# A state-space scan: half of the products with C on transposed states by ScalarE, and residual seams shared with GpSimd

**Profile.** The page is one execution under the profiler, slowest core; times in us unless marked ns, Lnnn a source line. Parts: engine busy times, 40 slices in busy tenths (PEclk is TensorE's granted clock), DMA queues, the critical chain, the costliest instruction groups (busy, mean ns, idle before and its releaser), DMA issues. The chain is left out here.

```text
span 2074.4 us, 43770 instructions
## 1 busy us (share of the span) xinstructions
PE 1605.9 (77%) x11660; PEld 1199.4 (58%) x11660; DVE 1648.2 (79%) x4404; ACT 1359.6 (66%) x4252; POOL 1202.1 (58%) x1684
## 2 busy tenths in 40 slices
PE   3888888881799999896999998949666665666475
PEld 2666666660466666683666666836454554554365
DVE  4887777784899999555899996557699999999644
ACT  2897888894577778544777776448755555554445
POOL 1665666661577777424677765400389999999300
PEclk9999999995899999997999999979889999899688
DMA  5100000000000000000000000000243344333001
GB/s 158 25 2 2 2 1 2 1 1 1 1 1 0 0 0 0 1 1 1 2 0 0 0 0 1 1 0 6 109 159 142 142 148 150 147 144 142 18 12 41
DMA packets 28880, 81.22 MB, mean 39 GB/s; under 512 B 6868, under 2 KB 19136, under 8 KB 20416
## 3 DMA queue, kind: packets, MB, share of 16 engines
q1 hardware_dynamic: 28736, 79.70, 10.9%
HBM read 77.07 MB, written 2.62 MB: 38 GB/s over the span
## 5 line engine op out<-in xcount | busy, mean ns | idle before, releaser
L1582 PE MATMUL ps<-Y,ident 128*128 128x256 f32 x1024 | 287.0, 438 | 169.5 <-POOL Y L1466 97.7
L761 POOL TENSOR_SCALAR w_probs<-w_probs,w_sum 128x192 f32<-128x192 f32 (+1 forms) x512 | 250.5, 508 | 189.8 <-DVE w_sum L895 188.6
L1582 PEld LDWEIGHTS ps<-Y,ident 128*128 128x128 f32 x1024 | 217.5, 220 | 235.3 <-POOL Y L1466 110.5
L1508 ACT ACTIVATE ps<-m_dt,m_A 128x255 f32 (+1 forms) x512 | 213.3, 462 | 203.4 <-DVE ps L1539 135.7
L443 POOL TENSOR_SCALAR a_probs<-a_probs,a_sum 128x256 f32<-128x256 f32 x512 | 242.0, 491 | 168.5 <-DVE a_sum L545 168.5
L1460 POOL TENSOR_TENSOR Y<-m_bcb,m_du 128x1024 f32<-128x1024 f32 x128 | 301.5, 2371 | 27.9 <-PE ps L1582 27.2
L812 ACT ACTIVATE w_probs<-w_scores,w_min 128x192 f32<-128x192 f32 (+1 forms) x512 | 212.1, 417 | 106.3 <-DVE w_min L889 105.4
L484 ACT ACTIVATE a_probs<-a_scores,a_min 128x256 f32<-128x256 f32 x512 | 253.5, 500 | 18.2 <-DVE a_min L539 18.1
L539 DVE CUSTOM_DVE_ANT_0 a_scores<-ps,a_dist 128x256 f32<-128x256 f32 x512 | 186.5, 420 | 58.0 <-PE ps L623 31.8
L751 POOL TENSOR_TENSOR w_rs<-w_qk,w_xpos 128x256 f32<-128x256 f32 x256 | 207.1, 838 | 33.0 <-DVE w_qk L865 29.9
L1539 DVE TENSOR_TENSOR_SCAN ps<-ps,Y 128x1024 f32<-128x1024 f32 x96 | 219.7, 2289 | 3.1
(11 more groups left out here) (192 smaller groups left out, 3809.5 us busy)
## 6 DMA issues: line engine op xcount, KB each, us to landing
m_bcb<-m_bc_rows SPq DMA_DIRECT2D x64, 1024.0 KB, 4.7
X<-in_x SPq DMA_DIRECT2D x4, 512.0 KB, 6.7
out_x<-X SPq DMA_DIRECT2D x8, 256.0 KB, 2.3
w_qkv<-in_wqkv SPq DMA_DIRECT2D x2, 768.0 KB, 4.5
a_copies_in<-in_copies SPq DMA_DIRECT2D x1, 1024.0 KB, 7.0
g_w<-in_w SPq DMA_DIRECT2D x2, 341.0 KB
a_rope<-in_rope SPq DMA_DIRECT2D x1, 512.0 KB, 3.8
w_wo<-in_wo SPq DMA_DIRECT2D x2, 256.0 KB, 4.8
```

The source lines that it names most:

```text
L761: e.tensor_scalar(pr, pr, SM[:, m, s, j:j + 1], 1.0, ALU.mult, ALU.mult).then_inc(S["n_ready"], 1)
L1508: e.activation(decay(k)[:, n * SEQ + 1:(n + 1) * SEQ], DT[:, ch, bass.ds(i, 1), 1:SEQ].rearrange("p a s -> p (a s)"), ACT.Exp, scale=A[:, ...
L1582: ins = e.matmul(ps[:, ABANK + m, ch * SEQ:(ch + 1) * SEQ], ident[:, :], HB[:, k % NH, n, :], start=(k == 0 and n == 0), stop=(k == NPC - ...
```

**Starting point.**

| | whole span, busy us (share) | in the scan, busy us |
|---|---|---|
| TensorE matmul | 1605.9 (77%) | 295.67 |
| VectorE | 1648.2 (79%) | 448.21 |
| ScalarE | 1359.6 (66%) | 241.22 |
| GpSimd | 1202.1 (58%) | 409.94 |

**Task.**

```python
xz = x @ W_in
xb, z = jnp.split(xz, 2, axis=-1)                # 256 channels
xb = silu(causal_conv4(xb) + conv_b)
dt_low, Bm, Cm = jnp.split(xb @ W_x, [64, 80])   # 16 states
dt = softplus(dt_low @ W_dt + b_dt)
A = -jnp.exp(A_log)
def step(h, inp):                                # over 256 positions
    dA = jnp.exp(A * dt_t[..., None])
    h = h * dA + (x_t * dt_t)[..., None] * B_t[:, None, :]
    y = jnp.einsum('bdn,bn->bd', h, C_t)
    return (h, y)
out = ((y + xb * D) * silu(z)) @ W_out
...
x = x + layernorm(state_space(layernorm(x)))
```

**Patch.** A piece becomes 2 states of both halves of the channels, of the same size. The decays, the scans and the inputs keep their number and size. In the odd pieces VectorE scans into PSUM and multiplies with C as before. In the even ones the scan stays in SBUF; TensorE transposes each state (four 128 x 128 transposes into one bank of PSUM), ScalarE copies it out with a scale that is C of the position, now a value of the partition, and TensorE transposes it back while it adds it to the sum (is_transpose into the open accumulation). GpSimd multiplies nothing with C any more. C by position comes from 64 small products with W_x at the start of the block. B and C arrive in 12 smaller DMAs a sequence (4 before). In the seams GpSimd norms groups 3 and 7 and adds groups 2 and 6, VectorE adds one group ahead of the statistics, the loops are unrolled, and the normed copy in Y is shared among three engines.

```diff
 DIN, NST, DTR, NCONV = 256, 16, 64, 4
 CH = DIN // P
...
-            stored = sem(tag + "_stored")
+            normed = [sem(f"{tag}_normed_{g}") for g in range(NT // GROUP)]
+            added = [sem(f"{tag}_added_{g}") for g in range(NT // GROUP)]
+            stat_done, y_made, stored = sem(tag + "_stat"), sem(tag + "_y"), sem(tag + "_stored")
             norm = Norm(tag)
+            NG = NT // GROUP
+            POOL_NORMS = [g for g in range(NG) if g % 4 == 3]
+            POOL_ADDS = [g for g in range(NG) if g % 4 == 2]
...
+            def add(e, g):
+                e.wait_ge(normed[g], GROUP)
+                e.tensor_tensor(group(X, g), group(X, g), group(Z, g), ALU.add).then_inc(added[g], 1)
...
+                    for g in range(NG + 1):
+                        if g < NG and g not in POOL_ADDS:
+                            add(e, g)
+                        if g and not final:
+                            e.wait_ge(added[g - 1], 1)
+                            for k in range((g - 1) * GROUP, g * GROUP):
+                                e.bn_stats(STAT[:, k, :], one(X, k)).then_inc(stat_done, 1)
...
+                        for k in range(NT):
+                            if k % 8 in (0, 2, 4, 6):
+                                e.tensor_scalar(one(Y, k), one(X, k), RSTD[:, k:k + 1], NMR[:, k:k + 1], ALU.mult, ALU.add).then_inc(y_made, 1)
...
+                    for g in range(NG):
+                        if g not in POOL_NORMS:
+                            for k in range(g * GROUP, (g + 1) * GROUP):
+                                e.activation(one(Z, k), one(Z, k), ACT.Identity, scale=RSTD[:, k:k + 1], bias=NMR[:, k:k + 1]).then_inc(normed[g], 1)
...
+                        for k in range(NT):
+                            if k % 8 in (1, 5):
+                                e.activation(one(Y, k), one(X, k), ACT.Identity, scale=RSTD[:, k:k + 1], bias=NMR[:, k:k + 1]).then_inc(y_made, 1)
...
+                @block.gpsimd
+                def _(e):
+                    e.wait_ge(norm.nmr, 1)
+                    for g in range(NG):
+                        if g in POOL_NORMS:
+                            for k in range(g * GROUP, (g + 1) * GROUP):
+                                e.tensor_scalar(one(Z, k), one(Z, k), RSTD[:, k:k + 1], NMR[:, k:k + 1], ALU.mult, ALU.add).then_inc(normed[g], 1)
+                    for g in POOL_ADDS:
+                        add(e, g)
+                    if into_y:
+                        e.wait_ge(norm.nmr, 2)
+                        for k in range(NT):
+                            if k % 8 in (3, 7):
+                                e.tensor_scalar(one(Y, k), one(X, k), RSTD[:, k:k + 1], NMR[:, k:k + 1], ALU.mult, ALU.add).then_inc(y_made, 1)
...
+                PN = 2
+                NPC, NH, NW = NST // PN, 4, 4
+                VECTOR = (1, 3, 5, 7)
+                TURNED = [k for k in range(NPC) if k not in VECTOR]
+                PAIR = [([*VECTOR] + TURNED).index(k) for k in range(NPC)]
+                NV, NA = len(VECTOR), PN * len(TURNED)
...
+                DA_BANK, H_BANK, ABANK, TBANK = 0, 4, 6, 7
+                BB = tb("m_b_rows", [P, NPC, PN, SEQ])
+                CB = tb("m_c_rows", [P, NV, PN, SEQ])
+                CT = tb("m_c_turned", [P, BATCH * TPB * NST])
+                WT = tb("m_weighed", [P, NW, TPB, DIN])
...
+                HB = Y[:, :, :].rearrange("p t d -> p (t d)").rearrange("p (k n c s) -> p k n c s", n=PN, c=CH, s=SEQ)
...
+                def left(i, k):
+                    i, k = i + k // NPC, k % NPC
+                    if k in VECTOR:
+                        return R["hc_used"], i * NV + VECTOR.index(k) + 1
+                    return R["t_psum"], i * NA + turned(k, PN - 1) + 1
...
-                            for q in range(NSH):
-                                if i:
-                                    for k in range(CH * q, CH * q + CH):
-                                        e.wait_ge(*weighed(i - 1, k))
-                                e.dma_start(BCB[:, q, :, :, :].rearrange("p a n s -> p (a n s)"),
-                                            bc_rows[i:i + 1, q * 2 * NQ * SEQ:(q + 1) * 2 * NQ * SEQ].to_broadcast([P, 2 * NQ * SEQ])).then_inc(bc_in[q], 16)
...
+                            for k in range(NPC):
+                                past(e, R["dbx_ready"], (i - 1) * NPC + k + 1)
+                                at = PAIR[k] * PN * SEQ
+                                e.dma_start(BB[:, k, :, :].rearrange("p n s -> p (n s)"), bc_rows[i:i + 1, at:at + PN * SEQ].to_broadcast([P, PN * SEQ]))\
+                                 .then_inc(b_in[k], 16)
+                                if k in VECTOR:
+                                    v = VECTOR.index(k)
+                                    past(e, R["hc_vector"], (i - 1) * NV + v + 1)
+                                    e.dma_start(CB[:, v, :, :].rearrange("p n s -> p (n s)"),
+                                                bc_rows[i:i + 1, NST * SEQ + at:NST * SEQ + at + PN * SEQ].to_broadcast([P, PN * SEQ])).then_inc(c_in[v], 16)
...
+                            if k == 0:
+                                e.wait_ge(R["du_ready"], (i + 1) * CH)
+                            e.wait_ge(b_in[k], (i + 1) * 16)
+                            past(e, *left(i, k - NH))
+                            e.tensor_tensor(HB[:, k % NH, :, :, :], BB[:, k, :, :].unsqueeze(2).to_broadcast([P, PN, CH, SEQ]),
+                                            DU[:, m, :, :].unsqueeze(1).to_broadcast([P, PN, CH, SEQ]), ALU.mult).then_inc(R["dbx_ready"], 1)
...
-                        def decays(i, m, k):
-                            q, ch = k // CH, k % CH
-                            if k == 0:
-                                wait_alone(e, R["dt_ready"], i + 1)
-                            past(e, R["h_ready"], i * NPC + k - 1, alone=True)
-                            for n in range(NQ):
-                                e.activation(decay(k)[:, n * SEQ + 1:(n + 1) * SEQ], DT[:, ch, bass.ds(i, 1), 1:SEQ].rearrange("p a s -> p (a s)"), ACT.Exp,
-                                             scale=A[:, ch, q * NQ + n:q * NQ + n + 1]).then_inc(R["da_ready"], 1)
+                        def decays(s):
+                            def of(i, m, k):
+                                if s == 0:
+                                    if k == 0:
+                                        wait_alone(e, R["dt_ready"], i + 1)
+                                    past(e, R["h_ready"], i * NPC + k - 1, alone=True)
+                                n = PAIR[k] * PN + s
+                                for ch in range(CH):
+                                    at = (s * CH + ch) * SEQ
+                                    e.activation(decay(k)[:, at + 1:at + SEQ], DT[:, ch, bass.ds(i, 1), 1:SEQ].rearrange("p a s -> p (a s)"), ACT.Exp,
+                                                 scale=A[:, ch, n:n + 1]).then_inc(R["da_ready"], 1)
+                            return of
...
+                        def weigh(s):
+                            def of(i, m, k):
+                                if isinstance(i, int) and i * NA + turned(k, s) == 0:
+                                    e.wait_ge(R["ct_psum"], 1)
+                                    e.activation(CT[:, :], ps[:, TBANK, :], ACT.Copy).then_inc(R["ct_ready"], 1)
+                                    e.wait_ge(R["ct_ready"], 1)
+                                past(e, R["wt_used"], i * NA + turned(k, s) - NW + 1)
+                                wait_alone(e, R["t_psum"], i * NA + turned(k, s) + 1)
+                                for t in range(TPB):
+                                    c = bass.ds(i * (TPB * NST) + t * NST + PAIR[k] * PN + s, 1)
+                                    e.activation(WT[:, slot(m, k, s), t, :], ps[:, TBANK, t * DIN:(t + 1) * DIN], ACT.Copy, scale=CT[:, c])\
+                                     .then_inc(R["wt_ready"], 1)
+                            return of
...
                         def step(k, piece, sequence):
-                            piece(1, decays)
-                            if k == 1:
+                            for s in range(PN):
+                                piece(1, decays(s))
+                                piece(-1, weigh(s), TURNED)
+                            if k == 4:
+                                sequence(1, z_copy)
+                            if k == 2:
                                 sequence(-2, softplus)
-                            if k == 6:
-                                sequence(1, z_copy)
...
                         def scan(i, m, k):
-                            hb = HB[:, k % NH, :, :].rearrange("p n s -> p (n s)")
-                            h = hb if k in POOLED else ps[:, H_BANK:H_BANK + 2, :].rearrange("p a n -> p (a n)")
+                            hb = HB[:, k % NH, :, :, :].rearrange("p n c s -> p (n c s)")
```

(126 more changed lines are left out.)

36 lines of the change are left out of this document (4 added, 32 removed).

**Forecast.** The prediction took VectorE to bound the scan before and after. From 2080 us it took 39 for products with C, added 8 for gaps and 5 for the start, and took 13 for seams: 2041 us, range 2024 to 2063.

**Outcome.** New time over old: 0.9634, so faster.

The changed kernel takes 2006.33 us (median of four runs, 1990.61 to 2008.95) against 2080.14 us before: 0.9634 of it, with a 95% interval of 0.9582 to 0.9687. The changed kernel's own runs spread over 18 us, so differences of a few microseconds between kernels are read from the traces and not from the medians.

The account below looks back on a forecast made before the run.

Parts of the forecast that it names:

- bounding engine: Scan: VectorE, busy 448.2 of 454.6 us, sets the length before the change and still bounds after it.
- the main cause: Scan: VectorE multiplies 64 pieces with C instead of 96, at 1.225 us each, which takes off 39 us.
- late start: Start of the scan: C by position has to be there before the first weighing; put at 5 us.
- The chain through TensorE and ScalarE: Even pieces of the scan: transposes through one bank and ScalarE's waits leave VectorE gaps, put at 8 us.
- that case: Scan: transposes, weighings and decays outlast VectorE's work beside them, 1.1 us lost per pair; about 2099 us; slower: chance 0.08.
- The step that failed: Scan: VectorE's busy 448.2 us taken as its list; GpSimd's loss of 32 products noted, with no gain counted for it.
- The seams: Four seams between stages: adding one group ahead and GpSimd's share save up to 5 us in three, 3 in the last; 13 counted.

**Why the direction was right and the size was wrong.**

The forecast was 2041 us, 2024 to 2063; the measured time is 2006.33 us. Direction and bounding engine were right; the main cause is the one named. Beside it one term was put at nothing and two were mis-sized: 19 us of step-size operations and 15 us of seams were missed, and 11 us of a late start that were missed too hid part of that.

- **The main cause of the gain: two of VectorE's six products with C a sequence went to TensorE and ScalarE.** The forecast took 32 products at 1.225 us, 39 us. With 32 products, two a sequence, done a second time by VectorE, the changed kernel took 2045.71 us, 39 us more than its 2006.33. Its scan was 44 to 49 us longer, 9.1 of them waits of VectorE for TensorE, which leaves 35 to 40 for the products put back. VectorE was busy for 448.2 of the scan's 454.6 us before and for 378.0 of the last 390.2 after, and no other engine's list covered any of them.
- **The chain through TensorE and ScalarE**, on which the transposed states pass, was put at 8 us of gaps, and that held: in the middle of the changed scan VectorE waited 3.5 + 1.8 us for ScalarE. That it should bound the scan did not come. The 2099 us given for that case leave out the late start that it names; with its 5 us its terms add up to 2103.
- **The step that failed: VectorE's 448.2 us were read as work.** Some 19 us of them, in 14 of the 16 sequences, were waiting. VectorE's step-size operation, which adds the softplus term into dt once a sequence, reads and writes SBUF alone. Before the change it ran beside a GpSimd product in every sequence but the first and took 2.03 us in the mean; after it, it took 0.67 us, with the same code (28.4 and 9.4 us for 14). The forecast noted that GpSimd loses 32 products and drew nothing from it; with them gone, GpSimd is idle at that moment, waiting for TensorE, or just ending a product. With a spare GpSimd product put there, the operation took 2.03 us where the product was first and 0.68 us where it was second, in one execution, and the scan got 6 to 11 us longer (the kernel took 2013.36 us). The row was to be had in the trace of before: the first of these operations, with GpSimd still idle, took 0.69 us. On this the Trainium skill has a rule, on its page "SBUF — State Buffer" in the section "Who interferes with whom": a VectorE instruction with two SBUF inputs contends with a GpSimd instruction that reads SBUF, and the later one blocks until the other ends. This case's traces agree, with the 2.03 and 0.68 us above.
- **The seams were mis-sized: 13 us forecast, 27.9 by the two traces, 26 by the run that kept the old seams** (2032.34 us). A seam adds four tiles to x and takes their statistics in each round. One seam's round of 2.15 us was read, VectorE's waits of 0.48 us were priced, and not all of that was counted. In two other seams the rounds after the first were 2.36 to 2.39 us long; the statistics themselves got shorter, from between 0.98 and 1.11 us a round in the counted loop to 0.86 us unrolled; and the normed copy of the first seam had no term, though the stretch that holds it fell from 11.5 to 7.2 us. With GpSimd taken out of the new seams they were 8.3 us longer; the other 20 us come from the order and the unrolling, which no run tells apart.
- **The start was mis-sized the other way: 5 us forecast, 16.3 measured.** The 64 products for C by position lasted 27 us at a granted clock of 0.50, and VectorE waited 16.28 us for decays that come behind them on ScalarE's list. With these products left out the wait was 0.88 us and the kernel took 1984.67 us.

In sum, by the two traces: the scan got 42.2 us shorter with the 16.3 us of the late start in it, 58.5 us without. The 32 products that left VectorE's list last 39 us and the step-size operation is 19 us shorter, less some 7 us of VectorE's waits for ScalarE and TensorE behind the start. The remaining 7 us are only in part accounted for: from the start of a product with C to that of VectorE's next instruction it was, where that waited for no other engine, 1.22 us in the mean before and 1.14 after, which is some 4 us. With the start's 16 us back, the seams' 28 and 2 us that unchanged stages were longer, that is the 68 us between the two spans.

**What to carry to other kernels.**

Before an engine's busy time is taken as its work, compare one operation's shortest and usual duration: where they differ by a factor of three with one shape, as here, the difference can be a wait in disguise, and a change to another engine can move it. When work moves off a saturated engine, the setup that the new path needs has to be priced at the clock and at the moment at which it will run, for here a whole list queued behind it. A loop's waits are to be read in every place where it runs, not in one.

**What the runs showed of the hardware.**

- An operation of VectorE on SBUF alone and a GpSimd product from SBUF to SBUF exclude each other, in either order: 0.68 and 2.26 us with VectorE first, 1.81 and 2.03 us with GpSimd first. Where VectorE came second, its operation ended 0.55 us after the product it waited for: at 1676.88 behind 1676.33 in the kernel before, at 1680.38 behind 1679.83 with the spare product. The wait is recorded as busy time. VectorE's scans and products with C, which take one operand from PSUM, show no such wait beside GpSimd's products: all 128 scans of the changed kernel took 2.27 to 2.30 us, all 64 products 1.21 to 1.23.
- TensorE stayed at a granted clock of 0.50 (1.2 GHz) for as long as the 64 products lasted, though it paused for nothing. Windows of the changed kernel:

```profile
1455.00:1459.00 4.00, 3.15 (x12) 1.80 (x12) 0.69 (x2) 2.29 (x7) 0.00 (x0) 1.00 0.03 8
1459.00:1461.00 2.00, 1.12 (x4) 0.69 (x4) 0.00 (x0) 0.83 (x2) 0.00 (x0) 0.88 0.07 16
1461.00:1463.00 2.00, 0.73 (x3) 0.41 (x3) 0.07 (x1) 1.26 (x3) 0.00 (x0) 0.50 0.00 0
...
1470.00:1480.00 10.00, 10.00 (x49) 10.00 (x48) 7.27 (x4) 3.17 (x8) 8.38 (x4) 0.50 0.87 276
1480.00:1490.00 10.00, 10.00 (x48) 9.97 (x47) 0.00 (x0) 0.00 (x0) 0.00 (x0) 0.50 0.14 48
...
1498.00:1506.00 8.00, 5.66 (x38) 4.42 (x36) 7.25 (x6) 7.81 (x20) 7.16 (x4) 0.99 0.46 101
```

TensorE was granted 2.4 GHz until about 1459, then it had little to do at the end of the stage before and fell to 0.50; through the products (128 instructions of 16 columns, each behind a 128 x 128 weight load of 333 ns) it kept 1.2 GHz while busy for 10.00 of 10.00 us, and with transposes and sums it was back at 0.99 while busy for 5.66 of 8 us. What sets the level there was not tried.
- The transposes that turn the weighed states back add into an open sum in PSUM at 0.13 us each (eight in a row take 1.04 us), no dearer than the 0.146 us of plain ones in the attention (149.0 us for 1,024).
